# Second layer's token mixing: keys summed against normalised nodes, queries kept in SBUF, two additions moved to GpSimd

## The chip, the cores and the metric

The program runs on one core of a Trainium2 chip. The metric is the device time of one execution in microseconds. A core has five engines with queues of their own: TensorE (matmul, PE in the rows; its weight loads are PEld), VectorE (DVE), ScalarE (ACT), GpSimd (POOL) and SyncE (SP, which here issues DMAs). They run side by side and wait for one another through semaphores only.

## The reference, cut to what matters

The program is a two-layer graph network over 6250 nodes of 256 features. The change lies in the second layer's token mixing, which stands between the projection for the graph attention and the graph attention itself:

```python
x, src, dst = ...                                   # x: 6250 x 256
xn = _layernorm(x, axis=-1)
x = x + _L1_gnn_ref(xn, ...) + _L1_mix_ref(xn[None], L1_mix_W_qkv, L1_mix_b_qkv, L1_mix_W_out, L1_mix_b_out)[0]
...
def _L1_mix_ref(x, W_qkv, b_qkv, W_out, b_out):
    qkv = x @ W_qkv + b_qkv
    q, k, v = jnp.split(qkv, 3, axis=2)
    q = q - jnp.mean(q, axis=2, keepdims=True)
    k = k - jnp.mean(k, axis=2, keepdims=True)
    q2 = q * q
    k2 = k * k
    q2s = jnp.sum(q2, axis=2, keepdims=True)
    k2s = jnp.sum(k2, axis=2, keepdims=True)
    k2 = _l2_normalize(k2 / (k2s + EPS_DIV), axis=-2)      # over the nodes
    q2 = _l2_normalize(q2 / (q2s + EPS_DIV), axis=-1)      # over the features
    kv = jnp.einsum('bnc,bnd->bcd', k2, v)
    t2 = jnp.einsum('bnc,bcd->bnd', q2, kv) / math.sqrt(N)
    attn = v + t2
    return attn @ W_out + b_out
```

## The kernel before, in words

The nodes are padded to 50 tiles of 128 rows. The node features `g.X` (128 x 50 x 256, f32) stay in SBUF for the whole program. The program is a row of phases; between two phases all engines meet at a barrier. Two phases matter here, and in both the tiles go in 25 pairs (buffers u = 0 and 1).

`project1_phase` normalises each tile into `XS`, transposes it on TensorE, stores the transposed tile to DRAM (`g.xT`), multiplies it with the graph weights and stores the projected rows.

`mix1_phase` begins with loads of its weights and a fold: the means over the features are taken out of the query and key weights, and `W_v @ W_out` and `b_v @ W_out + b_out` are computed once, so that `v @ W_out + b_out` (the residual) comes out of the same matmuls as q, k and v. Then a loop over the 25 pairs has these parts:

- `products(i)` (TensorE): per tile four matmuls of 512 columns give 1024 columns, q, k, v and the residual, and one matmul with a row of ones adds the residual's bias.
- `biased(i)` (VectorE): adds the bias to q, k and v from PSUM into `QKV`, one instruction of 768 columns per tile, then adds the residual to `g.X`. Since `QKV` holds v until TensorE has summed it, this waits for `sums` of the pair before (`s_acc`).
- ScalarE squares q and k with row sums, takes the fourth powers and the root; `normed(i)` (VectorE) is a chain of small instructions that ends in four `norm` multiplications; ScalarE squares the normalised keys (`KSQ`) and copies the transposed queries out of PSUM (`QT`).
- `sums(i)` (TensorE): per tile two transposes of the queries, two matmuls that add keys x v into `acc`, two that add the squared keys into `nrm`.

On TensorE the order is products(i+1), then sums(i); on VectorE normed(i), then biased(i+1). SyncE loads the transposed tiles and stores `QT` to DRAM (`g.q1`). After the loop a short tail turns the sums into one 256 x 256 matrix `KW` per feature, and a last loop over the 50 tiles loads the queries back, multiplies them with `KW` and adds the product to `g.X`. f32 matmuls appear in the trace as two records (two passes) each, so that four matmuls read x8. GpSimd has no compute in either phase; it clears the semaphores at a phase's end.

Of the kernel before, what the change touches and what calls it, by code (L numbers as in the profile page):

```python
# [53 lines left out]
def own(nc, name):  # L54

    return f"{name}_{nc.next_id()}"


def done(n):

    return n + 3
# [1962 lines left out]
def project1_phase(nc, g, w):  # L2024


    names = ["s_pre", "s_xs", "s_xtp", "s_xt", "s_pp", "s_pj", "s_as", "s_red"]
    with phase(nc, names, ["s_w", "s_t0", "s_t1", "s_p0", "s_p1"]) as (held, sems):
        s_pre, s_xs, s_xtp, s_xt, s_pp, s_pj, s_as, s_red, s_w, s_t0, s_t1, s_p0, s_p1 = sems
# [14 lines left out]
        with nc.Block() as block:  # L2044
            @block.sync
            def _(sp):
# [6 lines left out]

                def stored(i):
# [16 lines left out]
                stored(LAST)  # L2071
                for s in s_t:
                    sp.wait_ge(s, landed(LAST))
# [5 lines left out]
            def _(dve):  # L2079
# [36 lines left out]
                scores(LAST)  # L2116

# [61 lines left out]
def mix1_phase(nc, g, w):  # L2179


    names = ["s_fold", "s_root", "s_c1", "s_c2", "s_c3", "s_qkvp", "s_qkv", "s_sq", "s_sk", "s_s4", "s_a", "s_r", "s_rt", "s_m", "s_m2", "s_im",
             "s_fac", "s_n", "s_ksq", "s_acc", "s_qtp", "s_qt", "s_zero", "s_out", "s_kt", "s_kw", "s_add", "s_pp"]
    with phase(nc, names, ["s_w", "s_l0", "s_l1", "s_q0", "s_q1", "s_r0", "s_r1"]) as (held, sems):
        (s_fold, s_root, s_c1, s_c2, s_c3, s_qkvp, s_qkv, s_sq, s_sk, s_s4, s_a, s_r, s_rt, s_m, s_m2, s_im, s_fac, s_n,
         s_ksq, s_acc, s_qtp, s_qt, s_zero, s_out, s_kt, s_kw, s_add, s_pp, s_w, s_l0, s_l1, s_q0, s_q1, s_r0,
         s_r1) = sems
        s_l, s_q, s_rl = (s_l0, s_l1), (s_q0, s_q1), (s_r0, s_r1)
# [4 lines left out]
        W = sb("w_qkv", [P, 2, 4 * D])  # L2193
        B = sb("b_qkv", [P, 3 * D])
        WVT = sb("w_v_t", [P, 2, D])
        BV = sb("b_v", [P, 2])
        BO = sb("b_out", [1, D])
        RB = sb("res_bias", [1, D])
        WO = sb("w_out", [P, 2, D])
# [3 lines left out]
        QKV = sb("qkv", [P, 2, 3 * D])  # L2203
# [13 lines left out]
        QT = sb("qt", [P, 2, D])  # L2217
        QL = sb("ql", [P, 2, D])
        KV = sb("kv", [P, 2, D])
        NR = sb("nr", [P, 2])  # L2220
        NI = sb("ni", [P, 2])
        KT = sb("kt", [P, 2, D])
        KW = sb("kw", [P, 2, D])
        pq = held.enter_context(nc.psum_tensor(own(nc, "pq"), [P, 2, 1024], F32))
        acc = held.enter_context(nc.psum_tensor(own(nc, "acc"), [P, 2, D], F32))
        nrm = held.enter_context(nc.psum_tensor(own(nc, "nrm"), [P, 512], F32))
        pr = held.enter_context(nc.psum_tensor(own(nc, "pr"), [P, 2, 512], F32))
        HT = T // 2
        NWT = 16 * 6
        with nc.Block() as block:  # L2230
            @block.sync
            def _(sp):
                for s in (*s_l, *s_q, *s_rl):
                    sp.sem_inc(s, 16)
                sp.dma_start(WVT[:, :, :], w.L1_mix_W_qkv_t[2 * D:3 * D, :].rearrange("(c p) o -> p c o", p=P)).then_inc(s_w, 16)
                sp.dma_start(BV[:, :], w.L1_mix_b_qkv[2 * D:3 * D].rearrange("(c p) -> p c", p=P),
                             allow_slow_non_contiguous=True).then_inc(s_w, 16)
                sp.dma_start(BO[:, :], w.L1_mix_b_out.partition_broadcast(1)).then_inc(s_w, 16)
                sp.dma_start(W[:, :, 0:3 * D], w.L1_mix_W_qkv.rearrange("(c p) o -> p c o", p=P)).then_inc(s_w, 16)
                sp.dma_start(B[:, :], w.L1_mix_b_qkv.partition_broadcast(P)).then_inc(s_w, 16)  # L2240
                sp.dma_start(WO[:, :, :], w.L1_mix_W_out.rearrange("(c p) o -> p c o", p=P)).then_inc(s_w, 16)

                def load(i):
# [5 lines left out]
                def store(i):  # L2249
                    for u in (0, 1):  # L2250
                        n = i * 2 + u
                        sp.wait_ge(s_qt, done(n))
                        sp.dma_start(flat(g.q1, n * P * D, [D, P], [1, D]), QT[:, u, :]).then_inc(s_q[u], 16)

                load(0)
                load(1)
                with sp.Fori(0, HT - 2) as i:
                    load(i + 2)
                    store(i)
                store(HT - 2)  # L2260
                store(HT - 1)
                for s in s_q:
                    sp.wait_ge(s, landed(HT - 1))
                with sp.Fori(0, HT) as i:
                    for u in (0, 1):
                        n = i * 2 + u
                        sp.wait_ge(s_pp, done(n - 2))
                        sp.dma_start(QL[:, u, :], flat(g.q1, n * P * D, [D, P], [1, D])).then_inc(s_rl[u], 16)

# [772 lines left out]
```

## Time and profile before

| what | us |
|---|---|
| median of 3 runs | 5650.28 (5648.9 to 5658.04) |
| profiled execution, its own time | 5668.22 |
| its span, first to last instruction | 5666.4 |
| busy in the span: TensorE / VectorE / GpSimd / ScalarE | 3826.8 / 3381.4 / 2784.1 / 1714.3 |
| mean granted TensorE clock over the span (1 is 2.4 GHz, 0.5 is 1.2 GHz) | 0.782 |

The span is 1.8 us shorter than the profiled execution's own time, which is itself 17.9 us above the median. The shares of the whole span are averages over about a dozen phases with different limits; the two phases above are about 570 us of it (2909 to 3483 us from the span's start).

### The profile page before, as it was taken

The numbers are of one execution on the slowest core, as the hardware profiler recorded it, in microseconds if no ns is written. First come the engines' busy times: TensorE is split into PE (matmuls) and PEld (weight loads), VectorE is DVE, ScalarE is ACT, GpSimd is POOL, SyncE is SP. The second block draws the span as 40 slices with busy tenths as digits, with TensorE's granted clock in tenths as the row PEclk, the third lists the DMA queues.
The fourth block names the chain that finished last, engine by engine and source line by source line (L and its number), as shares of the span: only waits on it lengthen the run. The fifth ranks groups of instructions, "written<-read, shape, count | busy, mean of one in ns | idle before, by whom it ended". The sixth has DMA issues, their size and how long they took to land. (4 is left out here: it accounts for less than half of the span.)

```text
span 5666.4 us, 87580 instructions
## 1 busy us (share of the span) xinstructions
PE 3826.8 (68%) x15238; PEld 2359.7 (42%) x15241; DVE 3381.4 (60%) x8773; ACT 1714.3 (30%) x5346; POOL 2784.1 (49%) x2242
## 2 busy tenths in 40 slices
PE   0667677677999996626937884777777775129990
PEld 0333222223777775514624442444444443116660
DVE  4654566667999996632453333777777777214443
ACT  1233344343333232100012321555555552001110
POOL 1655588687888885030030003777777761330006
PEclk9888888788999998655568998766666765569995
DMA  8455577676767677234232113444444430341114
GB/s 282 77 108 107 107 115 109 105 117 98 105 102 105 100 104 165 78 122 130 85 108 75 38 36 92 117 119 114 114 110 114 113 97 0 148 142 62 63 59 138
DMA packets 439410, 592.32 MB, mean 105 GB/s; under 512 B 67429, under 2 KB 375484, under 8 KB 436661
## 3 DMA queue, kind: packets, MB, share of 16 engines
q0 software_dynamic: 184000, 280.60, 28.5%
q1 hardware_dynamic: 225576, 258.61, 15.0%
q10 hardware_dynamic: 29664, 51.54, 2.4%
q14 instruction: 148, 1.20, 0.1%
q8 instruction: 22, 0.36, 0.0%
HBM read 328.75 MB, written 262.60 MB: 104 GB/s over the span
## 5 line engine op out<-in xcount | busy, mean ns | idle before, releaser
L355 POOL DMA_INDIRECT agg<-rows,idx x880 | 1528.8, 1737 | 502.6 <-ACT rows L333 267.2
L2596 POOL DMA_INDIRECT ring<-projected,ix x880 | 872.1, 991 | 879.6 <-ACT ix L2782 581.4
L2881 PE MATMUL pa<-weighted,one_hot 128*128 128x264 f32 x1760 | 785.1, 583 | 328.2 <-DVE weighted L2722 319.8
L368 PE MATMUL pr<-XN,mt 128*128 x1760 | 664.1, 466 | 21.8 <-issue 0.8
L2881 PEld LDWEIGHTS pa<-weighted,one_hot 128*128 128x128 f32 x1760 | 415.8, 270 | 586.1 <-issue 326.9
L1964 POOL DMA_INDIRECT y_in<-expert_out,expert_row x150 | 143.2, 955 | 854.7 <-PEq L1957 806.1
L339 ACT ACTIVATE mt<-pm 128x128 f32<-128x128 f32 x880 | 241.9, 275 | 755.5 <-PE pm L377 744.7
L2722 DVE TENSOR_TENSOR weighted<-ring,step_weight 128x264 f32<-128x264 f32 x880 | 365.7, 421 | 132.6 <-issue 124.4
L2731 DVE TENSOR_TENSOR XN<-pa,XN 128x264 f32 x880 | 376.4, 428 | 105.3 <-PE pa L2881 71.8
L333 ACT ACTIVATE rows<-pr 128x260 f32<-128x260 f32 x880 | 341.1, 388 | 314.0 <-PE pr L368 269.8
L2811 ACT ACTIVATE one_hot<-distance,ones 128x128 f32<-128x128 f32 x880 | 353.4, 402 | 247.3 <-PE pa L2881 227.0
L1095 PE MATMUL py<-z,WS 128*128 128x256 f32 x1700 | 399.6, 379 | 0.0
L368 PEld LDWEIGHTS pr<-XN,mt 128*128 128x128 f32 x1760 | 299.2, 213 | 126.7 <-issue 99.5
L377 PE MATMUL pm<-same_src,one_hot 128*128 128x128 bf16 x880 | 204.6, 233 | 213.5 <-ACT mt L339 157.1
L2807 ACT ACTIVATE distance<-iota,step_rel 128x128 f32<-128x128 f32 x880 | 341.4, 388 | 1.8
L1095 PEld LDWEIGHTS py<-z,WS 128*128 128x128 f32 x1700 | 322.9, 190 | 45.1 <-DVE z L1000 0.3
L1795 ACT ACTIVATE ha<-hb 128x512 f32<-128x512 f32 (+1 forms) x190 | 89.1, 469 | 795.9 <-DVE hb L1830 792.5
L1900 PE MATMUL ph<-XN,xt 128*128 x760 | 280.3, 529 | 30.8 <-issue 26.0
L915 PE MATMUL acc<-z,v 128*32 128x288 f32 (+1 forms) x1600 | 182.1, 536 | 172.4 <-DVE z L862 172.4
L1890 PE MATMUL px<-ident,xi 128*128 128x128 f32 x380 | 76.5, 338 | 302.9 <-DMA xi<-expert_in 302.9
L1922 PE MATMUL py<-w,ht 128*128 (+1 forms) x1028 | 280.5, 426 | 0.8 <-DVE ht L1854 0.8
L377 PEld LDWEIGHTS pm<-same_src,one_hot 128*128 128x128 bf16 x880 | 86.4, 98 | 454.5 <-issue 421.1
(366 smaller groups left out, 6347.3 us busy)
## 6 DMA issues: line engine op xcount, KB each, us to landing
src_rows<-srows SPq DMA_DIRECT2D x110, 512.0 KB, 4.9
agg<-WS ACTq DMA_DIRECT2D x16, 1625.0 KB, 27.4
agg_in<-agg SPq DMA_DIRECT2D x40, 650.0 KB, 7.3
xi<-expert_in SPq DMA_DIRECT2D x190, 128.0 KB, 2.0
expert_out<-yo ACTq DMA_DIRECT2D x190, 128.0 KB, 1.7
expert_in<-zeros SPq DMA_DIRECT2D x47, 512.0 KB, 5.3
agg<-rows,idx POOLq DMA_INDIRECT x880
ring<-projected,ix POOLq DMA_INDIRECT x880
```

The costliest lines, as they stand in the source:

```text
L333: act.activation(self.R[:, j % BATCH, :], self.pr[:, j % 2, 0:GW], ACT.Copy).then_inc(self.s_rc, 1)
L355: pool.indirect_dma_start(out=self.g.agg[a][:, :], out_offset=bass.IndirectOffsetOnAxis(ap=self.IDX[:, h, j:j + 1], axis=0), in_=self.R[:, ...
L368: pe.matmul(self.pr[:, j % 2, 0:GW], self.MT[:, j % 4, :], cut(self.g.XN, at * GW, [1, GW]), start=True, stop=True).then_inc(self.s_r, 1)
L377: pe.matmul(self.pm[:, 0:P], self.OH[:, j // BATCH, j % BATCH, :], self.S[:, j // BATCH, j % BATCH, :], start=True, stop=True).then_inc(se ...
L1095: last = pe.matmul(py[:, q, 0:M], g.WS[:, q, f, :], Z[:, f, :], start=False, stop=f == PAIRS - 1)
L1922: last = pe.matmul(py[:, u, 0:D], HT[:, u, c * P:(c + 1) * P], cut(W2, e * D + c * NE * D, [1, D]), start=c == 0, stop=c == HC - 1)
L2596: pool.indirect_dma_start(out=RG[:, b, j, :], out_offset=None, in_=flat(g.xp, 0, [XW, NP], [1, XW]), in_offset=bass.IndirectOffsetOnAxis(a ...
L2722: dve.tensor_tensor(out=PR[:, j % 4, :].rearrange("p (h d) -> p h d", d=HW1), in0=cut(RG, (b * U + j) * XW, [HW1, H], [1, HW1]), in1=cut(W ...
L2731: dve.tensor_tensor(out=cut(g.XN, at * AW, [1, AW]), in0=pa[:, j % 4, 0:AW], in1=cut(g.XN, at * AW, [1, AW]), op=ALU.add).then_inc(s_acc, 1)
L2807: act.activation(DF[:, j % 4, :], g.iota[:, :], ACT.Abs, bias=cut(g.rel, k, [1, 1]), scale=-1.0).then_inc(s_df, 1)
L2811: act.activation(OH[:, j % 4, :], DF[:, j % 4, :], ACT.Relu, bias=g.ones[:, 0:1], scale=-1.0).then_inc(s_oh, 1)
L2881: pe.matmul(pa[:, j % 4, 0:AW], OH[:, j % 4, :], PR[:, j % 4, :], start=True, stop=True).then_inc(s_pa, 1)
```

## The change

- Instead of keys x v the loop sums keys x normalised nodes: kv = k2' v = (k2' xn) W_v + (k2' 1) b_v', so v is no longer computed per tile. `project1_phase` keeps each normalised tile, copied by GpSimd into `xs_kept` (128 x 50 x 257, the last column is one). `products` gives 768 columns (q, k, residual) instead of 1024, `biased` handles 512 columns, and it does not wait for the sums any more.
- The residual's bias is broadcast to all rows once and added to `g.X` by GpSimd, a tile at a time, four tiles ahead; the matmul with a row of ones is gone from the loop.
- The squared keys are added up by GpSimd into `k_sq_sum`; the two matmuls into `nrm` are gone from the loop, and TensorE sums over the rows once, after it.
- The transposed queries go to `g.XN` in SBUF; the stores to `g.q1` and the loads back are gone. The last loop is written out for 50 tiles and takes turns over four PSUM places instead of two.
- The six weight loads are issued in `project1_phase`, behind its own two loads, and waited for at its end.
- The tail gets two more transposing matmuls, two more rank-one matmuls for b_v, and two small copies.

The diff, cut to its core:

```diff
@@ project1_phase
+                sp.dma_start(mix.WVT[:, :, :], w.L1_mix_W_qkv_t[2 * D:3 * D, :].rearrange("(c p) o -> p c o", p=P)).then_inc(s_mw, 16)
...
+                sp.dma_start(mix.W[:, :, 0:2 * D], w.L1_mix_W_qkv[:, 0:2 * D].rearrange("(c p) o -> p c o", p=P)).then_inc(s_mw, 16)
+                sp.dma_start(mix.B[:, :], w.L1_mix_b_qkv[0:2 * D].partition_broadcast(P)).then_inc(s_mw, 16)
+                sp.dma_start(mix.WO[:, :, :], w.L1_mix_W_out.rearrange("(c p) o -> p c o", p=P)).then_inc(s_mw, 16)
...
                         dve.wait_ge(s_xtp, done(n - 2))
+                        dve.wait_ge(s_keep, done(n - 2))
                         dve.tensor_scalar(out=XS[:, u, :], ...).then_inc(s_xs, 1)
...
+            @block.gpsimd
+            def _(pool):
...
+                        pool.wait_ge(s_xs, done(n))
+                        pool.tensor_copy(cut(mix.XS, n * (D + 1), [1, D]), XS[:, u, :]).then_inc(s_keep, 1)
@@ mix1_phase
                         dve.wait_ge(s_qkvp, done(n))
-                        dve.wait_ge(s_acc, done(n - 2))
                         dve.wait_ge(s_sk, done(n - 2))
-                        dve.tensor_tensor(out=QKV[:, u, :], in0=pq[:, u, 0:3 * D], in1=B[:, :],
-                                          op=ALU.add).then_inc(s_qkv, 1)
+                        dve.tensor_tensor(out=QK[:, u, :], in0=pq[:, u, 0:2 * D], in1=B[:, :],
+                                          op=ALU.add).then_inc(s_qk, 1)
...
+                        dve.wait_ge(s_res, n + 1)
+                        dve.tensor_tensor(out=x, in0=pq[:, u, 2 * D:3 * D], in1=x, op=ALU.add).then_inc(s_root, 1)
...
-                        act.wait_ge(s_acc, done(n - 2))
+                        act.wait_ge(s_ka, done(n - 2))
                         act.activation(KSQ[:, u, :], NQ[:, u, D:2 * D], ACT.Square).then_inc(s_ksq, 1)
...
-                        act.activation(QT[:, u, :], pr[:, u, 0:D], ACT.Copy).then_inc(s_qt, 1)
+                        act.activation(cut(g.XN, n * D, [1, D]), pr[:, u, 0:D], ACT.Copy).then_inc(s_qt, 1)
...
+            @block.gpsimd
+            def _(pool):
...
+                def residual(n):
+                    pool.tensor_tensor(out=cut(g.X, n * D, [1, D]), in0=cut(g.X, n * D, [1, D]), in1=RBB[:, :],
+                                       op=ALU.add).then_inc(s_res, 1)
+                def squares(n, u):
+                    pool.wait_ge(s_ksq, done(n))
+                    pool.wait_ge(s_ka, done(n - 1))
+                    pool.tensor_tensor(out=KA[:, :], in0=KSQ[:, u, :], in1=KA[:, :], op=ALU.add).then_inc(s_ka, 1)
...
                         for c in (0, 1):
-                            for a, b in ((0, 512), (512, 1024)):
+                            for a, b in ((0, 512), (512, 768)):
...
-                        pe.matmul(pq[:, u, 3 * D:4 * D], g.ones[0:1, 0:P], RB[0:1, :], start=False,
-                                  stop=True).then_inc(s_qkvp, 1)
...
-                        pe.wait_ge(s_ksq, done(n))
                         for c in (0, 1):
-                            pe.matmul(acc[:, c, :], NQ[:, u, D + c * P:D + (c + 1) * P], QKV[:, u, 2 * D:3 * D],
-                                      start=False, stop=False)
-                        for c in (0, 1):
-                            last = pe.matmul(nrm[:, c:c + 1], KSQ[:, u, c * P:(c + 1) * P], g.ones[:, 0:1],
-                                             start=False, stop=False)
+                            last = pe.matmul(acc[:, c, 0:X1], NQ[:, u, D + c * P:D + (c + 1) * P],
+                                             cut(mix.XS, n * X1, [1, X1]), start=False, stop=False)
...
+                pe.wait_ge(s_ka, done(T - 1))
+                for c in (0, 1):
+                    last = pe.matmul(pq[:, 0, c:c + 1], KA[:, c * P:(c + 1) * P], g.ones[:, 0:1], start=True, stop=True)
...
-                with pe.Fori(0, HT) as i:
-                    for u in (0, 1):
-                        n = i * 2 + u
-                        pe.wait_ge(s_rl[u], landed(i))
-                        pe.wait_ge(s_add, done(n - 2))
+                for n in range(T):
+                    if n >= 4:
+                        pe.wait_ge(s_add, n - 3)
+                    for c in (0, 1):
+                        last = pe.matmul(out_of(n), cut(g.XN, n * D + c * P, [1, P]), KW[:, c, :], start=c == 0, stop=c == 1)
```

How it stands on TensorE inside the loop over the pairs, before: the second tile of products(i+1) and the first tile of sums(i) (a row gives the line of that kernel, the instruction, out<-in and the shape).

```order
L2444 MATMUL pq<-w_qkv,xt 128x512 x4
L2447 MATMUL pq<-res_bias,ones 128x256
L2453 ISA
L2454 REGISTER_ALU
L2456 MATMUL pr<-ident,norm 128x128 x2
L2460 MATMUL acc<-qkv,norm 128x256 x2
L2463 MATMUL nrm<-ones,k_sq 128x1 x2
```

And the same place of the changed kernel:

```order
L2475 MATMUL pq<-w_qk_fold,xt 128x512
L2475 MATMUL pq<-w_qk_fold,xt 128x256
L2475 MATMUL pq<-w_qk_fold,xt 128x512
L2475 MATMUL pq<-w_qk_fold,xt 128x256
L2482 ISA
L2483 REGISTER_ALU
L2485 MATMUL pr<-ident,norm 128x128 x2
L2488 ISA
L2488 MATMUL acc<-xs_kept,norm 128x257 x2
```

Two of the four product matmuls have half the columns, and the matmuls into `nrm` and with the row of ones are not there.

On GpSimd, between the opening of the mixing phase and its end, the kernel before has no row; the changed one has these (`res_bias_all` is the bias on all rows, `k_sq` the squared keys of a tile):

```order
L2430 TENSOR_TENSOR X<-X,res_bias_all 128x256 x4
L2440 UNCONDITIONAL_BRANCH
L2440 ISA
L2430 TENSOR_TENSOR X<-X,res_bias_all 128x256
L2434 REGISTER_ALU
L2435 REGISTER_ALU
L2436 TENSOR_TENSOR k_sq_sum<-k_sq,k_sq_sum 128x256
L2430 ISA
L2430 TENSOR_TENSOR X<-X,res_bias_all 128x256
L2436 TENSOR_TENSOR k_sq_sum<-k_sq,k_sq_sum 128x256
```

Four additions are issued ahead of the loop, and per pair two more and two additions of squared keys, each of the latter behind a wait for ScalarE's `KSQ` of that tile.

## Rows read from the trace of the kernel before

**Rows 1.** Busy time by stretch: length, PE, PEld, DVE, ACT, POOL, granted clock, DMA share, GB/s

```profile
3038.00:3376.00 338.00, 298.79 (x980) 158.60 (x978) 128.56 (x545) 113.00 (x446) 0.00 (x0) 0.96 0.12 37
3376.00:3395.00 19.00, 14.43 (x36) 9.49 (x36) 4.02 (x15) 1.78 (x5) 0.00 (x0) 0.55 0.09 29
3395.00:3483.00 88.00, 55.48 (x200) 33.95 (x200) 21.22 (x50) 0.00 (x0) 0.00 (x0) 1.00 0.24 72
```

**Rows 2.** Waits of the loop over the pairs: total us, times, longest

```profile
DVE qkv L2303 <- PE nrm L2463: 174.5, 48, 8.0
```

**Rows 3.** Timeline of TensorE, one pair: start us, us, instruction, idle before and releaser

```profile
3155.99 3.67 PE L2444 MATMUL pq<-w_qkv,xt 128*128 128x512 f32 x8 [1.47 <-DVE X L2308]
...
3159.59 0.69 PE L2447 MATMUL pq<-res_bias,ones 1*128 1x256 f32 x2
...
3160.22 3.70 PE L2444 MATMUL pq<-w_qkv,xt 128*128 128x512 f32 x8
...
3164.47 0.44 PE L2456 MATMUL pr<-ident,norm 128*128 128x128 f32 x2
...
3164.75 1.03 PE L2460 MATMUL acc<-qkv,norm 128*128 128x256 f32 x4
...
3165.61 0.50 PE L2463 MATMUL nrm<-ones,k_sq 128*128 128x1 f32 x4
...
3165.98 0.41 PE L2456 MATMUL pr<-ident,norm 128*128 128x128 f32 x2
...
3169.07 3.67 PE L2444 MATMUL pq<-w_qkv,xt 128*128 128x512 f32 x8 [1.47 <-DVE X L2308]
```

**Rows 4.** Timeline of VectorE: residual added to X, first and last pair

```profile
3049.13 0.75 DVE L2308 TENSOR_TENSOR X<-pq,X 128x256 f32<-128x256 f32 x2
...
3373.02 0.74 DVE L2308 TENSOR_TENSOR X<-pq,X 128x256 f32 x2
```

**Rows 5.** Busy time of TensorE and granted clock in two microseconds of the loop

```profile
3077.00:3079.00 2.00, 2.00 (x3) 0.50 0.00 0
```

**Rows 6.** Timeline of ScalarE and VectorE in the loop, parts of one pair

```profile
3154.15 0.42 ACT L2391 ACTIVATE squares<-qkv 128x256 f32<-128x256 f32 x1 [0.41 <-DVE qkv L2303]
...
3156.44 0.40 ACT L2397 ACTIVATE fourth<-squares 128x256 f32<-128x256 f32 x1
...
3158.68 1.14 DVE L2346 TENSOR_SCALAR norm<-squares,fac 128x256 f32<-128x256 f32 x4
...
3165.03 0.38 ACT L2411 ACTIVATE qt<-pr 128x256 f32<-128x256 f32 x1 [4.76 <-PE pr L2456]
```

**Rows 7.** Timeline of the mixing phase's start: first load issued, fold, first products

```profile
3019.94 0.40 SPq L2235 DMA_DIRECT2D w_v_t<-in_L_mix_W_qkv_t_dram  x1
...
3028.93 1.22 DVE L2275 TENSOR_REDUCE mean_w<-w_qkv 128x4 f32<-128x1024 f32 x1 [12.89 <-DMA w_out<-in_L_mix_W_out_dram]
...
3037.31 6.03 PE L2444 MATMUL pq<-w_qkv,xt 128*128 128x512 f32 x8
```

**Rows 8.** Last loop, TensorE by line: busy us, mean ns, idle before and releasers

```profile
L2491 PE MATMUL pr<-kw,ql 128*128 128x256 f32 x200 | 55.5, 403 | 30.5 <-DMA ql<-q_t 28.8 <-DVE kw L2371 1.1
```

**Rows 9.** Timeline of the last loop: its first eight passes and its last addition

```profile
3395.03 1.99 PE L2491 MATMUL pr<-kw,ql 128*128 128x256 f32 x8 [1.07 <-DVE kw L2371]
...
3480.06 0.42 DVE L2378 TENSOR_TENSOR X<-pr,X 128x256 f32 x1 [1.10 <-PE pr L2491]
```

**Rows 10.** GpSimd additions and copies elsewhere: duration ns min/median/max, first and last start

```profile
L680 POOL TENSOR_TENSOR X<-X,res_bias x50: 715/746/1705, 142.1 to 177.9; 128x256 f32 x50
...
L1566 POOL COPY XN<-xs x100: 395/402/535, 2366.9 to 4830.4; 128x256 f32 x100
```

**Rows 11.** A VectorE instruction with two SBUF inputs: duration ns min/median/max

```profile
L297 DVE TENSOR_TENSOR one_hot<-iota_b,step_rel x110: 1205/1214/22104, 142.3 to 2178.4; 128x1024 bf16<-128x1024 bf16 x110
```

**Rows 12.** Timeline of VectorE while those additions run

```profile
149.98 0.94 DVE L547 TENSOR_TENSOR qkv<-pq,b_qkv 128x768 f32<-128x768 f32 x1
...
157.64 22.10 DVE L297 TENSOR_TENSOR one_hot<-iota_b,step_rel 128x1024 bf16<-128x1024 bf16 x1
```

More of the change, by code:

```diff
@@ L2021, with mix1_weights, sb, project1_phase @@
 DIV_EPS, NORM_EPS = 1e-7, 1e-12
[L2024 to L2029, printed above, removed]
+def mix1_weights(nc, g, held):
+    def sb(name, shape):
+        return held.enter_context(nc.sbuf_tensor(own(nc, name), shape, F32))
+    m = Bag()
+    m.W = sb("w_qk_fold", [P, 2, 3 * D])
+    m.B = sb("b_qk", [P, 2 * D])
+    m.WVT = sb("w_v_t", [P, 2, D])
+    m.BV = sb("b_v", [P, 2])
+    m.BO = sb("b_out", [1, D])
+    m.WO = sb("w_out", [P, 2, D])
+    m.XS = sb("xs_kept", [P, T, D + 1])
+    return m
+def project1_phase(nc, g, w, mix):
+    names = ["s_pre", "s_xs", "s_xtp", "s_xt", "s_pp", "s_pj", "s_as", "s_red", "s_keep"]
+    with phase(nc, names, ["s_w", "s_mw", "s_t0", "s_t1", "s_p0", "s_p1"]) as (held, sems):
+        s_pre, s_xs, s_xtp, s_xt, s_pp, s_pj, s_as, s_red, s_keep, s_w, s_mw, s_t0, s_t1, s_p0, s_p1 = sems
         s_t, s_p = (s_t0, s_t1), (s_p0, s_p1)
@@ L2232, in _ @@
             def _(sp):
-                for s in (*s_l, *s_q, *s_rl):
+                for s in s_l:
                     sp.sem_inc(s, 16)
[L2235 to L2243, printed above, removed]
+                with sp.Fori(0, HT) as i:
                     for u in (0, 1):
@@ L2364, in _ @@
                 for c in (0, 1):
-                    last = dve.tensor_scalar(out=KV[:, c, :], in0=acc[:, c, :], scalar1=NR[:, c:c + 1], scalar2=None,
+                    last = dve.tensor_scalar(out=KV[:, c, :], in0=acc[:, c, 0:X1], scalar1=NR[:, c:c + 1], scalar2=None,
                                              op0=ALU.mult)
@@ L2409, in _ @@
                         act.wait_ge(s_qtp, done(n))
[L2410 to L2412 removed]
+                        act.activation(cut(g.XN, n * D, [1, D]), pr[:, u, 0:D], ACT.Copy).then_inc(s_qt, 1)
                 act.wait_ge(s_out, 1)
                 act.activation(NR[:, :], NR[:, :], ACT.Sqrt, bias=g.zero[:, 0:1]).then_inc(s_out, 1)
+            @block.gpsimd
+            def _(pool):
+                pool.sem_inc(s_ka, 1)
+                pool.memset(KA[:, :], 0.0).then_inc(s_ka, 1)
+                pool.wait_ge(s_rb, 1)
+                def residual(n):
[5 more added lines that the diff above has]
+                    pool.tensor_tensor(out=KA[:, :], in0=KSQ[:, u, :], in1=KA[:, :], op=ALU.add).then_inc(s_ka, 1)
+                for n in range(AHEAD):
+                    residual(n)
+                with pool.Fori(0, (T - AHEAD) // 2) as i:
+                    for u in (0, 1):
+                        residual(i * 2 + u + AHEAD)
+                        squares(i * 2 + u, u)
+                for n in range(T - AHEAD, T):
+                    squares(n, n % 2)
             @block.tensor
             def _(pe):
[L2418 removed]
+                for s in (s_qkvp, s_acc, s_qtp):
                     pe.sem_inc(s, 2)
                 def zero(start, stop):
[L2422 to L2426 removed]
+                    for b in (0, 1):
+                        last = pe.matmul(acc[:, b, :], g.zrow[0:1, 0:P], g.zrow[0:1, :], start=start, stop=stop)
+                    last.then_inc(s_zero, 1)
                 for m in (0, 1):
@@ L2430, in _ @@
                 for c in (0, 1):
-                    last = pe.matmul(nrm[0:1, 0:D], BV[:, c:c + 1], WO[:, c, :], start=c == 0, stop=c == 1)
+                    last = pe.matmul(acc[0:1, 0, 0:D], BV[:, c:c + 1], WO[:, c, :], start=c == 0, stop=c == 1)
                 last.then_inc(s_fold, 1)
                 pe.wait_ge(s_c3, 2)
+                pe.matmul(pr[:, 0, 0:D], g.ones[0:1, 0:P], RB[0:1, :], start=True, stop=True).then_inc(s_fold, 1)
                 zero(True, False)
@@ L2476, in _ @@
                     for d in (0, 1):
-                        last = pe.transpose(pr[:, d, c * P:(c + 1) * P], KV[:, c, d * P:(d + 1) * P], g.ident[:, :])
+                        pe.transpose(pr[:, d, c * P:(c + 1) * P], KV[:, c, d * P:(d + 1) * P], g.ident[:, :])
+                    last = pe.matmul(pq[0:1, 1, c * P:(c + 1) * P], KV[:, c, D:X1], g.ident[:, :], start=True, stop=True)
                 last.then_inc(s_kt, 1)
```

141 lines of the change are left out of this document (62 added, 79 removed).

## The prediction

> **What bounds the kernel now.** I first cut the stretch from 3019 to 3483 us into its parts by the table of busy time by stretch [rows 1]. In the loop over the pairs TensorE is busy for 299 of 338 us at a clock of 0.96, while VectorE and ScalarE work for 129 and 113 and GpSimd for nothing: TensorE sets the pace, with holes. The holes are in the timeline of one pair [rows 3]: its products begin at 3155.99 and the next pair's at 3169.07, a period of 13.08 us, and each begins after a wait of 1.47 us for VectorE's addition of the residual to X. That addition is late because the bias addition before it is late, and the waits say for whom: 174.5 us in 48 waits for the matmuls into `nrm` [rows 2], the end of the sums. So in each pair products, sums, bias addition and residual addition stand in a row, although VectorE has time to spare. The first and the last residual addition are 323.89 us apart [rows 4], which is 24 periods of 13.08 (313.9) and 10.0 more. Six of the 24 periods are longer, by 1.7 us each: the two microseconds behind one of the waits ran at the granted clock of 0.50, 1.2 GHz [rows 5]; the loop's 0.96 instead of 1 is these stretches. In the last loop TensorE is busy for 55 of 88 us at full clock [rows 1] and waits 28.8 us for the queries' loads [rows 8]. Ahead of the loop, VectorE and TensorE start the fold at 3028.93, when the last weights land, 9.0 us after SyncE issued the first load at 3019.94 [rows 7].
>
> **The change part by part.**
>
> *The period of the loop.* All from one pair [rows 3]. (a) The products of a tile are eight passes from 3155.99 to 3159.59, 0.45 each. Four of them get half the columns: 4 x 0.225 = 0.9 less, 1.8 per pair. (b) The bias matmul takes 3159.59 to 3160.22, 0.63, twice: 1.26. (c) The matmuls into `nrm` take 3165.61 to 3165.98, 0.37, twice: 0.74. (d) The wait of 1.47 goes if nothing else is late. 13.08 - 1.8 - 1.26 - 0.74 - 1.47 = 7.81. The column of ones makes the passes into `acc` 257 columns instead of 256; I count nothing for it.
>
> *Is anything else late at 7.8?* Count from TensorE's start of products(i+1). They take 13.08's 8.48 (3155.99 to 3164.47) less 1.8 and 1.26, so 5.4. The transposes of sums(i) begin at 5.4 for the first tile and 1.14 later (0.28 and 0.86) for the second, at 6.6. ScalarE's copy of the second tile's queries starts 0.56 after its transposes, as at 3165.03, and takes 0.38 [rows 6]: to 7.5. Then it is free to square the next pair, 0.3 before the period ends. Four squares of 0.42 take 1.7; from the fourth powers at 3156.44 to the end of the four `norm` multiplications at 3158.68 + 1.14 are 3.4 [rows 6]. So a pair is normalised 4.8 into the next period, before its transposes are due at 5.4. VectorE then adds the first bias (512 columns lie between 0.37 for half of an X addition pair [rows 4] and 0.94 for 768 [rows 12]; I take 0.7) to 5.5, the second from 5.8, when the products are out, to 6.5, and the first residual to 6.9. TensorE could go on at 7.1 and comes at 7.8. There are 0.7 us of slack, and the wait has no successor. Without a wait I expect no stretch of half clock either, since the low clock came behind the waits. Likeliest period 7.8; the bounds are 7.4 (the 256-column passes at the 0.215 of the `acc` passes, and no seams between groups) and 8.6 (ten per cent more). From first to last residual addition: 24 x 7.8 = 187 instead of 323.9, **-136.7**, bounds -146 and -117.
>
> *GpSimd's additions.* The same instruction, X plus a broadcast row of 256 columns, runs in the first layer: 0.746 us median, 1.705 at most [rows 10]. Four per pair are 3.0 us (6.8 at the worst), under 7.8. They come in a burst: the squared keys release two, and the two residuals go between and behind them, until the next pair's keys. The keys' squares end about 5.0 after the squares of that pair begin, so the burst covers 4.9 to 7.9 on that clock, when VectorE does bias and residual additions, with one input in PSUM. Such an instruction took 0.94 us in the middle of GpSimd's stream [rows 12], not longer than elsewhere. VectorE's chain up to `norm` lies ahead of the burst. I count nothing; the cover is the 0.7 us of slack. The residuals are four tiles ahead, so VectorE's new wait for them is met.
>
> One rule of the Trainium skill speaks against this part: its page "GPSIMD Engine Reference" (sections "Key points" and "Engine selection") says that GpSimd shares its SBUF interfaces with VectorE, in conflict with VectorE instructions that have two SBUF inputs or run in a two-port mode, and that elementwise additions belong on VectorE, being about twice as slow on GpSimd. The trace agrees on both counts, 0.746 here against about 0.4 on VectorE, and the 22.10 us of the first rival below. By the rule alone one would put the additions on VectorE's path; by the rows they fit beside it.
>
> *The start.* The loads move into the projection phase: the fold begins 9.0 earlier [rows 7]. Added are a copy of one row (as an X addition, 0.4) and the broadcast matmul with its copy (two passes, about 1.0 at half clock). The first products get shorter: they start at half clock (eight passes in 6.03), so the four halved passes save 1.7 on the first tile and 0.9 on the second, and the two bias matmuls 1.3. 1.4 - 9.0 - 3.9 = **-11.5**. In the projection phase the loads may hold up the first stores behind them: between nothing and the 9.0 that they took. I take **+1**, near nothing, since the first tile has to be normalised and transposed before there is a store. The 50 copies by GpSimd (0.402 each [rows 10]) finish within their pair; VectorE's wait for the copy two tiles back costs nothing.
>
> *The tail.* From the last residual addition at 3373.02 to the first pass of the last loop at 3395.03 are 22.0 us [rows 4, 9], mostly at half clock (0.55 [rows 1]). ScalarE now begins the last pair's squares later relative to that addition (7.5 against 6.5 in the count above, where before they began ahead of it): +1.8. At half clock the `nrm` groups save 2 x 0.74, the sum over `k_sq_sum` costs about 1.0, the column matmuls 0.9, the small copy 0.4, the rank-one matmuls 1.7. Sum **+4.3**, bounds 2 and 8.
>
> *The last loop.* It takes 3395.03 to 3480.48, 85.5 us [rows 9]. Eight passes take 1.99 with about 0.4 of drain, so 0.227 a pass and 0.91 a tile; 50 tiles 45.5 and 1.3 behind. With the queries in SBUF and four places nothing else is due; VectorE needs 0.42 a tile [rows 9]. **-38.7**, bounds -40 and -34. The 50 stores and loads of queries go with it; they were hidden in the first loop.
>
> *Sum:* -136.7 - 11.5 + 1 + 4.3 - 38.7 = -181.6. The profiled span of 5666.4 would become 5484.8 (execution 5486.6); the median of the runs lies 17.9 below the profiled execution, so I set it off against the median: 5650.28 - 181.6 = **5469 us**. With all lower bounds 5456, with all upper ones 5502 (project phase 9, tail 8).
>
> **The rivals.**
>
> *GpSimd holds up VectorE's chain.* For it: in the first layer one VectorE instruction with two SBUF inputs took 22.10 us instead of 1.21 and ended when GpSimd's stream did (start 157.64, last addition started 177.9) [rows 10 to 12]. VectorE's small multiplications have two SBUF inputs. Against: the stream is here cut into bursts of 3.0 us, off the chain. Were an instruction of the chain held for a whole burst, 3.0 less 0.7 of slack makes 2.3 a pair, 55 in all: 5524. Chance 8%.
>
> *Another wait in place of the old one.* If the round trip ScalarE, VectorE, TensorE is 2.2 us longer than in my count (0.7 of slack used up), TensorE again waits 1.5 a pair: period 9.3, +36, 5505. For it: the trip has many semaphores; against: each step was read with its wake-up. 6%.
>
> *The half clock stays.* If every period has one stretch of 1.7 us lost, 24 x 1.7 = 41: 5510. Against: the last loop has longer holes and the clock 1.00 [rows 1]. 5%.
>
> *The written-out last loop is no faster*, its waits being VectorE's and not the loads': 5508. Against: the releaser named is the load [rows 8], and VectorE's work is half of TensorE's. 4%.
>
> *Slower than before:* GpSimd becomes the bound of the loop. It decides when the period is 181.6 / 24 = 7.6 longer than forecast, 15.4, so at 3.8 us per addition, held by VectorE's reads. The longest seen is 1.705. At 4.0 us: period 16, 5650 + 15 = 5665. 2%.
>
> **How the numbers follow.** My forecast has 75%, the rivals 25. The range reaches from the sum's lower bounds, with some room, to the second and fourth rival: 5450 to 5508; outside are the first and third rival and the slower case, 15%. Within 0.2% is about what a measurement of this kernel can tell from no change, 11 us; no case ends there: 1%. Faster 97%, slower 2%.
>
> **What would show it.** The period between residual additions 7.8 with no wait of TensorE for VectorE; granted clock 1.0 in the loop; GpSimd's additions about 0.75; VectorE's wait for sums gone; fold 9 us earlier; last loop 47 us. It is wrong if VectorE's `norm` chain shows instructions stretched beside GpSimd's, if TensorE waits for the queries' copy or the loads of tiles, or if the low clock returns.

## The result, and the profile after

The changed kernel takes 5436.71 us (median of 4 runs, 5424.57 to 5445.9) against 5654.16 for the kernel before on the same chip: 0.9609 of the time, 95% interval 0.9595 to 0.9623, some 217 us less. The forecast was 5469, range 5450 to 5508: the direction was right, the gain that was forecast was 36 us too small. The profiled execution has a span of 5431.1 us.

Busy time by stretch of the changed kernel: start (from SyncE's first load of the mixing to VectorE's first residual addition), loop, tail, last loop, and the graph attention behind it, which the change does not touch. The columns are those of [rows 1].

```profile
3001.52:3019.94 18.42, 16.32 (x34) 8.09 (x34) 6.36 (x16) 1.29 (x5) 3.44 (x5) 0.69 0.08 21
3019.94:3195.34 175.40, 174.84 (x666) 116.71 (x667) 111.95 (x530) 106.22 (x427) 64.50 (x93) 1.00 0.12 35
3195.34:3219.81 24.47, 16.66 (x48) 9.20 (x46) 6.38 (x29) 5.05 (x20) 1.81 (x3) 0.68 0.00 1
3219.81:3266.13 46.32, 45.85 (x200) 39.63 (x200) 21.23 (x50) 0.00 (x0) 0.00 (x0) 0.95 0.00 0
3270.35:4416.90 1146.55, 783.24 (x2096) 443.52 (x2097) 857.54 (x2860) 652.74 (x1945) 864.97 (x879) 0.72 0.43 117
```

In the loop TensorE is now busy for 174.84 of 175.40 us at full clock, where [rows 1] had 299 of 338 at 0.96. The same 24 periods took 323.89 us [rows 4]: **-148.5**. Start -10.8, the projection ahead of it +1.1, tail +2.5, last loop -39.1: -194.8 in all that the change touches.

The last stretch answers to this one of the kernel before, same code and same data:

```profile
3485.10:4654.40 1169.30, 814.37 (x2097) 472.02 (x2097) 862.06 (x2860) 652.13 (x1945) 871.13 (x880) 0.68 0.42 115
```

It is **22.7 us shorter**, with a granted clock of 0.72 instead of 0.68. The rest of the difference of the two spans, 235.3 us, is -19.5 ahead of the touched phases and some +2 behind them, around that stretch. The 19.5 is chance between executions, as the next two profiles show; the 22.7 comes back in them.

TensorE's timeline of one pair of the changed kernel, which answers to [rows 3] (the view ends inside its last row):

```profile
3101.26 5.32 PE L2475 MATMUL pq<-w_qk_fold,xt 128*128 128x512 f32 x16
3106.42 0.38 PE L2485 MATMUL pr<-ident,norm 128*128 128x128 f32 x2
3106.64 1.03 PE L2488 MATMUL acc<-xs_kept,norm 128*128 x4
3107.50 0.38 PE L2485 MATMUL pr<-ident,norm 128*128 128x128 f32 x2
3107.72 1.03 PE L2488 MATMUL acc<-xs_kept,norm 128*128 x4
3108.59 1.88 PE L2475 MATMUL pq<-w_qk_fold,xt 128*128 128x512 f32 x5
```

The period, from one start of the products to the next, is 7.33 us (forecast 7.81), and no row names a wait. Products of a pair take 5.16 (counted 5.4), sums 2.17 (counted 2.4).

### The profile page after: what moved, and what is told of

Its sections match the earlier page's. It is cut to its first block and busy times, and to the rows that moved or that the text cites. A ratio compares the mean times of both kernels' runs of the same rounds, so it can differ in the third digit from the quotient of the medians.

```text
span 5431.1 us, 86827 instructions
## 1 busy us (share of the span) xinstructions
PE 3664.3 (67%) x14954; PEld 2292.5 (42%) x14955; DVE 3365.2 (62%) x8775; ACT 1713.2 (32%) x5347; POOL 2865.8 (53%) x2394
## 5 line engine op out<-in xcount | busy, mean ns | idle before, releaser
L2910 PE MATMUL pa<-weighted,one_hot 128*128 128x264 f32 x1760 | 755.3, 556 | 337.7 <-DVE weighted L2751 326.4
L2910 PEld LDWEIGHTS pa<-weighted,one_hot 128*128 128x128 f32 x1760 | 389.1, 256 | 603.6 <-issue 319.2
L2760 DVE TENSOR_TENSOR XN<-pa,XN 128x264 f32 x880 | 376.5, 428 | 83.1 <-PE pa L2910 58.0
```

Source lines behind the costliest of these rows:

```text
L2760: dve.tensor_tensor(out=cut(g.XN, at * AW, [1, AW]), in0=pa[:, j % 4, 0:AW], in1=cut(g.XN, at * AW, [1, AW]), op=ALU.add).then_inc(s_acc, 1)
L2910: pe.matmul(pa[:, j % 4, 0:AW], OH[:, j % 4, :], PR[:, j % 4, :], start=True, stop=True).then_inc(s_pa, 1)
```

## The experiments

Times are medians; ratios are to the kernel before on the same chip, and they, not the medians, compare runs from different chips, where the kernel before took 5652 to 5663 us. "The stage" is the graph attention behind the mixing, first gather to last; its length is from one profiled execution of each run. Loop lengths run from the first to the last of the 50 residual additions: 175.8 us in the changed kernel.

**Both kernels again.**

> The kernel before, unchanged, profiled a second time. The profile after has the graph attention of the second layer 22.7 us shorter (first ring load to last 1146.6 against 1169.3 us) at a granted clock of 0.73 against 0.68, although the change touches nothing in it. Theory A, chance: that stage varies between executions of one program, so this profile may lie anywhere between 1140 and 1175, its length going with its clock. Theory B, the change causes it (a tensor in DRAM less, or what ran ahead of it): this profile gives 1166 to 1172 and a clock of 0.68 again.

> The changed kernel, unchanged, profiled a second time and timed more often. Theory A (chance): the graph attention of the second layer is anywhere between 1140 and 1175 us, and the touched stretches repeat within 1 us each: loop 148.5 less than before, start 10.8 less, last loop 39.2 less. Theory B (the change causes it): 1144 to 1149 us at a clock of 0.73 again. The difference of medians should come out near 217 us by B; by A near 195 plus or minus 15, with single runs scattered over some 20 us.

Before: 5662.47 (a single execution), stage 1166.5 at a granted clock of 0.69. Changed: 5438.33, 0.9604 (0.9591 to 0.9617), stage 1143.7 at 0.72. The projections of the two begin within 0.5 us of each other (first normalisation at 2908.75 and 2908.25), so the 19.5 was chance. From there to the stage's first gather they take 573.9 and 376.2 us, -197.7; the stage makes -22.8, the rest +1.1 behind it. The stage's gain repeats (-22.7, then -22.8): theory A, that the gain is chance, falls.

**What shortens the stage: three wrong ideas.** The freed tensor's address:

```
+    g.q1 = nc.dram_tensor("q1_t", [NP * D], F32)
```

> The changed kernel with the tensor in DRAM that the change took away (the queries, 6.5 MB) declared again, and not used, so that every later tensor has the address of before. Theory B1, the addresses of the rows that the second graph attention gathers decide its time: it goes back to 1166 to 1172 us, and the whole to about 5455. Theory A, chance, or B2, what ran ahead decides: 1140 to 1175, no different from the changed kernel's own runs (a median within 8 us of them).

5441.39, 0.9619 (0.9605 to 0.9633), stage 1138.4: not the addresses. Then the moment of entry, by VectorE fills at the end of the mixing (two in the changed kernel, three in the one before):

```
                 dve.wait_ge(s_add, T)
+                dve.memset(SQ[:, :, :], 0.0)
+                dve.memset(J4[:, :, :], 0.0).then_inc(s_add, 1)
+                dve.wait_ge(s_add, T + 1)
```

> The changed kernel with two more VectorE fills of tiles no longer used (1536 columns, about 1.4 us by the 0.912 us of a fill of 1024 columns) at the end of the mixing, so that the second graph attention starts 1.4 us later against the last work of TensorE. In the profiles of before that stage takes 1169 and 1167 us, in those of the changed kernel 1147, 1144 and 1138: the turns of 20.4 to 21 us are the same, but of before's turns every third from the 21st on takes 23.5 us, of the changed kernel's only some, from the 30th or later. Theory E, the moment at which the stage starts against the rise and fall of TensorE's granted clock decides from which turn the long turns repeat: another start gives another length, 1150 to 1175 here, and the whole 5445 to 5465. Rival C, the length scatters in any case without regard to the start, or is set by something else that the change did: 1138 to 1150 again and about 5439.

> The kernel before with three VectorE fills (2560 columns, about 2.3 us) at the end of the mixing. Theory E: the second graph attention, otherwise 1167 to 1169 us, becomes shorter, 1138 to 1155, and the whole about 5645, in spite of the 2.3 us of work added. Rival C: 1165 to 1172 again and a whole of about 5664.

Changed and late: 5452.76, 0.9626 (0.9612 to 0.964), stage 1159.4. Before and late: 5667.02, 1.0005 (0.9996 to 1.0013), stage 1169.1. The first half of the theory held and the second did not; the fills had also lengthened VectorE's program. So the next pair adds idle waits alone, for what has already come, this line four times:

```
+                dve.wait_ge(s_add, T)
```

> The changed kernel with four more waits of VectorE at the end of the mixing, all for what has already come, so that only its program is four instructions longer ahead of the second graph attention. In the kernel with the sums waited for, VectorE stood idle for 5.4 us once in three turns of that stage (17 times, at the return of its loop), against 4.6 in the changed kernel and 4.5 before, and its stage of 1164.8 us is longer than its clock of 0.72 would lead one to expect. Theory P, where VectorE's program lies decides that gap: it grows to 5.2 to 5.6 us here, the stage to 1150 to 1170, the whole to 5445 to 5460. Rival: the gap stays 4.4 to 4.8 and the stage 1136 to 1150.

> The kernel before with the same four idle waits of VectorE ahead of the second graph attention. All three profiles of before and its late variant have that stage at 1166 to 1169 us, all six of the changed kernel and its variants at 1138 to 1165. Theory P, the place of the program decides: gap and stage change, and if the lock of the turns to the clock hangs on that gap, the stage may come out anywhere from 1140 to 1185. Rival, something the change did decides it: 1164 to 1172 and the whole within 5 us of before.

Changed: 5436.85, 0.9611 (0.9598 to 0.9624), the stage in its profile 1159.9. Before: 5657.24, 0.9999 (0.999 to 1.0009), stage 1163.7. VectorE's idle gap at the return of the stage's loop did not grow as theory P had it (4.7 us in the mean, 4.6 in the changed kernel), and the medians did not move. The profiled execution of the changed kernel with four waits is the slowest of its five (5453.03, the others 5432.79 to 5441.24), so its 1159.9 is not typical of that kernel; VectorE's waits in it are shown below.

**What shortens the stage: VectorE's program.** The changed kernel writes its last loop out, 50 waits and 50 additions on VectorE. So ninety idle waits went on VectorE and TensorE at the same place of the kernel *before*, then on each alone (VectorE's are shown):

```
                 dve.wait_ge(s_add, done(T - 1))
+                for _ in range(90):
+                    dve.wait_ge(s_add, done(T - 1))
```

> The kernel before with 90 idle waits at the end of the mixing on VectorE and on TensorE, all for what has already come, 2 to 5 us of work: its programs become longer ahead of the second graph attention by about as much as the changed kernel's written-out last loop makes them. Theory P, the length of the programs ahead decides how that stage's turns lie against the clock: 1138 to 1160 us in place of 1164 to 1169, and the whole 5 to 25 us less. Rival, something else of the change (or the data it leaves behind) decides: 1163 to 1170, the whole 2 to 6 us more.

> The kernel before with the 90 idle waits on VectorE alone, at the end of the mixing. With them on VectorE and TensorE the second graph attention fell from 1166 to 1140.5 us and the whole by 28.6. Theory V, VectorE's longer program does it (it has the loop whose return leaves the engine idle for 4.5 us once in three turns): again 1135 to 1150 here and the whole 15 to 30 us under before. Theory T, TensorE's does it: 1163 to 1170 here and the whole 1 to 5 us over before.

> The kernel before with the 90 idle waits on TensorE alone. Theory T: the second graph attention takes 1135 to 1150 us and the whole is 15 to 30 us under before. Theory V: 1163 to 1170 and the whole as before, within 5 us.

Both: 5623.19, 0.9953 (0.994 to 0.9965), stage 1140.5. VectorE alone: 5635.2, 0.9956 (0.9941 to 0.997), stage 1147.7. TensorE alone: 5667.49, 1.0011 (1.0002 to 1.002), stage 1169.1. Ninety waits for nothing on VectorE make the kernel before some 24 us faster. A later entry into the stage is not the reason: its first gather comes 4.62 us after the mixing's last addition in the kernel before, 9.01 with VectorE's waits and 8.04 with TensorE's. The stage with VectorE's waits, then with TensorE's:

```profile
3473.80:4621.50 1147.70, 786.15 (x2096) 446.08 (x2097) 857.98 (x2860) 652.75 (x1945) 860.15 (x879) 0.72 0.44 117
```

```profile
3479.40:4648.50 1169.10, 809.73 (x2097) 467.99 (x2097) 861.96 (x2860) 652.02 (x1945) 867.00 (x880) 0.68 0.43 115
```

VectorE's idle time in the stage shows what moves (total us, times, longest; "issue" is idle time that waits for nothing the profile shows). The kernel before:

```profile
DVE weighted L2722 <- issue: 121.8, 52, 4.9
...
DVE XN L2731 <- issue: 5.9, 18, 0.7
```

The changed kernel:

```profile
DVE weighted L2751 <- issue: 123.5, 52, 5.1
...
DVE XN L2745 <- issue: 1.5, 6, 0.5
...
DVE XN L2760 <- issue: 1.4, 2, 0.7
```

Before with 90 waits on VectorE, and the changed kernel with four:

```profile
DVE weighted L2724 <- issue: 122.9, 52, 4.9
...
DVE XN L2718 <- issue: 3.5, 14, 0.4
...
DVE XN L2733 <- issue: 0.7, 1, 0.7
```

```profile
DVE weighted L2755 <- issue: 132.4, 69, 5.2
```

Small gaps of some 0.3 us, up to one in each of the 18 rounds of the stage's loop (a round is three turns), fall at other instructions in these four profiles: at the additions to `XN` (L2731) in the kernel before, mostly at the rescaling of `XN` (L2745, L2718) in the two short cases, and as 17 more ahead of `weighted` with four waits added. Directly this is 3 us between the two kernels (5.9 against 1.5 + 1.4). The other 20 or so go with the granted clock (0.68 and 0.72): from one return of the loop to the next, the last eight rounds of the kernel before take 64.8 to 65.0 us, one like the other, and the same rounds of the changed kernel 62.2 to 64.7. How the place of a gap could bring that about is not settled.

Three things limit what this shows. No run gives the changed kernel a VectorE program of the old length, so that its own 22.7 us come from there is inferred from the kernel before. The gaps are not fixed by the program: the changed kernel's second profile has 13 at L2745, 3.6 us in all, and none at L2760, with a stage of 1143.7. And length is not the only thing that moves the stage. Eight profiles with VectorE's program as in the changed kernel, or one wait longer, give 1138.4 to 1146.6 in six, but 1153.9 in the two below whose edits are on TensorE and on GpSimd alone (the one-row matmul put back, and the addition set beside the norms), in both an execution that is the slowest or second slowest of its kernel's four. So one program's stage also scatters by some 15 us between executions.

**The wait put back.**

```
                         dve.wait_ge(s_qkvp, done(n))
+                        dve.wait_ge(s_acc, done(n - 2))
```

> The changed kernel with one wait put back: VectorE's bias addition again waits for the sums of two tiles earlier, which it no longer needs. My theory: the row products, sums, bias, residual stands again, TensorE waits about 1.5 us per pair for the residual addition, the period goes from 7.32 to 8.6 to 9.0 us and the low clock comes back in some pairs: 35 to 50 us in all. Rival 1: the wait was removed but what paid was the shorter sums and products alone, so the period stays within 0.2 us of 7.32 and the time within 5 us. Rival 2: every pair gets a stretch at half clock, period over 10, 65 us or more.

5491.74, 0.9705 (0.969 to 0.972): some 53 us more than the changed kernel on the same chip, over the 35 to 50 expected. TensorE's products of two pairs in a row (the view ends inside the second):

```profile
3105.36 5.40 PE L2476 MATMUL pq<-w_qk_fold,xt 128*128 128x512 f32 x16 [1.21 <-DVE X L2318]
...
3114.13 4.11 PE L2476 MATMUL pq<-w_qk_fold,xt 128*128 128x512 f32 x12 [1.21 <-DVE X L2318]
```

Period 8.77, as expected; the loop is 211.0 us, 35.2 more. Rivals 1 and 2 fall. But the clock stayed at 1.00 in spite of 24 waits, where I had the low clock come back. The other 18 us are the stage, 1164.8, and VectorE's gap at the return of its loop, 5.4 us in place of 4.6, 17 times, makes 14 of them. VectorE's program is longer by four waits, but with four idle waits at the mixing's end the gap was 4.7; so its length alone does not explain this, and the cause stays open. The row of these gaps:

```profile
DVE weighted L2752 <- issue: 137.1, 52, 5.8
```

**The one-row matmul put back**, with zeros:

```
+                        pe.matmul(pq[:, u, 2 * D:3 * D], g.ones[0:1, 0:P], g.zrow[0:1, 0:D], start=False,
+                                  stop=True).then_inc(s_qkvp, 1)
```

> The changed kernel with the one-row matmul put back behind each tile's products, with a row of zeros (GpSimd still adds the bias), so that only TensorE's time for it is added. By the prediction it costs its own 0.63 us per tile: period 7.32 + 1.26 = 8.58, 24 x 1.26 = 30 us in all. By my reading of the two profiles (the products of a pair are 5.16 us, 0.24 less than counted) the matmul also opens a gap behind it, 0.75 per tile: period 8.8, 36 us. Rival: TensorE has slack that takes it, period under 8.

5487.83, 0.9682 (0.9663 to 0.97). The loop takes 213.9 us, 38.1 more in 48 tiles: 0.79 us per tile, not the 0.63 that stands in [rows 3] from its start to the next instruction's. TensorE has no slack; the rival falls. By the ratios the whole is 41 to 44 us over the changed kernel. TensorE's timeline of one pair shows where the 0.79 comes from:

```profile
3125.92 2.74 PE L2475 MATMUL pq<-w_qk_fold,xt 128*128 128x512 f32 x8
3128.59 0.69 PE L2477 MATMUL pq<-zrow,ones 1*128 1x256 f32 x2
3129.22 2.85 PE L2475 MATMUL pq<-w_qk_fold,xt 128*128 128x512 f32 x8
3131.99 0.69 PE L2477 MATMUL pq<-zrow,ones 1*128 1x256 f32 x2
3132.62 0.44 PE L2486 MATMUL pr<-ident,norm 128*128 128x128 f32 x2
```

The row itself is 0.63 from start to start. But the products beside it take 2.67 and 2.77, where a tile of the changed kernel has 2.58 (5.16 / 2), and the transposes behind it 0.27 instead of 0.22: 0.33 more per pair, outside the instruction that causes it.

**GpSimd's additions doubled.** Behind each of its four additions of a pair stands one more whose result nobody reads. The results go to two tiles that are no longer needed, since a buffer of their own (4096 bytes per partition) did not fit into the SBUF that was left (2368).

```
+                def extra(j):
+                    pool.tensor_tensor(out=(WVT, WO)[j // 2][:, j % 2, :], in0=RBB[:, :], in1=RBB[:, :], op=ALU.add)
```

> The changed kernel with GpSimd's additions doubled: behind each of its four additions of a pair stands another of the same size whose result nobody reads. At 0.73 us each they are 5.9 of the 7.32 us of a period, so GpSimd works beside nearly all of VectorE's chain of small multiplications, norms included. My theory, no conflict worth counting: VectorE's operations keep their lengths within 10 per cent (norm 0.35, X addition 0.41), the period stays 7.3 to 7.5, the loop within 5 us of the changed kernel's 175.7. Rival, GpSimd and VectorE hold each other up where both read SBUF twice: VectorE's multiplications or GpSimd's additions stretch to 1 us and more, the period goes to 8.5 to 10, the loop 30 to 65 us longer.

5439.44, 0.9616 (0.9601 to 0.9631), loop 175.7: no cost. Yet one VectorE operation was stretched threefold, `a<-sums`, first in the changed kernel, then here (duration ns min/median/max):

```profile
L2323 DVE TENSOR_SCALAR a<-sums x50: 157/169/171, 3020.6 to 3198.2; 128x2 f32<-128x2 f32 x50
```

```profile
L2323 DVE TENSOR_SCALAR a<-sums x50: 156/531/660, 3028.9 to 3206.4; 128x2 f32<-128x2 f32 x50
```

That is outside the 10 per cent of my theory, which expected no conflict, and it cost nothing: TensorE is busy for 174.84 us of the loop, as in the changed kernel. The doubled stream still ended ahead of the norms, against my expectation. So, in the changed kernel, one addition of 512 columns was released just when they begin:

```
+                    pool.wait_ge(s_fac, done(i * 2 + 2))
+                    pool.tensor_tensor(out=WVT[:, :, :], in0=B[:, :].rearrange("p (c d) -> p c d", d=D),
+                                       in1=B[:, :].rearrange("p (c d) -> p c d", d=D), op=ALU.add)
```

> The changed kernel with one more GpSimd addition per pair, of 512 columns (1.2 to 1.5 us by 0.62 to 0.73 us for 256), released when the factors of the next pair's first tile stand, so that it lies beside the four norm multiplications of VectorE (0.35 us each, 1.14 in all), which the burst of the changed kernel ends before. With the additions doubled VectorE's operation on the sums, of 128x2 elements, took 0.53 to 0.64 us in place of 0.17 and ended with a GpSimd addition; the other small operations kept their lengths. Theory H, one operation of that kind on VectorE waits until GpSimd's running addition ends: the first norm takes 1.2 to 1.6 us, the residual addition to X comes about 1 us later, TensorE has some 0.5 us of slack and waits about 0.5 us per pair: period 7.6 to 8.0, loop 7 to 16 us longer. Rival N, no hold: norms 0.35 us, period 7.3, loop 175.7.

5454.15, 0.9644 (0.963 to 0.9659), loop 188.5, 12.8 more: theory H. By the ratios the whole is 20 to 23 us over the changed kernel, some 8 either way; what is over 12.8 is not in the loop. GpSimd's addition with the residual addition behind it, and VectorE's four norms beside them, together and the first two one by one:

```profile
3102.84 1.04 POOL L2445 TENSOR_TENSOR w_v_t<-b_qk 128x512 f32<-128x512 f32 x1 [3.26 <-DVE fac L2347]
3103.83 0.77 POOL L2430 TENSOR_TENSOR X<-X,res_bias_all 128x256 f32 x1
```

```profile
3102.91 2.37 DVE L2355 TENSOR_SCALAR norm<-squares,fac 128x256 f32<-128x256 f32 x4
...
3102.91 1.12 DVE L2355 TENSOR_SCALAR norm<-squares,fac 128x256 f32<-128x256 f32 x1
...
3103.94 0.81 DVE L2355 TENSOR_SCALAR norm<-squares,fac 128x256 f32<-128x256 f32 x1
```

And TensorE in the same pair:

```profile
3099.23 5.32 PE L2478 MATMUL pq<-w_qk_fold,xt 128*128 128x512 f32 x16
3104.88 0.43 PE L2488 MATMUL pr<-ident,norm 128*128 128x128 f32 x2 [0.33 <-DVE norm L2355]
...
3107.11 5.32 PE L2478 MATMUL pq<-w_qk_fold,xt 128*128 128x512 f32 x16
```

The norms take 2.37 us instead of 1.14. Two of the four are held: the first takes 1.12 instead of 0.35, beside GpSimd's 1.04, and the second 0.81, beside the residual addition that this edit puts behind it. Each ends within some 0.2 us of the GpSimd instruction beside it. The period is 7.88, 0.55 more; 1.23 - 0.55 leaves 0.68 of slack, and the prediction had 0.7.

**Loads and places.** The weight loads issued at the start of the mixing again; and two places instead of four for the last loop's results (`out_of(n)` gives `pr[:, n % 2, 0:D]`, wait for the addition two tiles back):

> The changed kernel with the six weight loads issued again at the start of the mixing. My theory: the start (first load to first residual addition, 18.4 us in the changed kernel from the same moment) becomes 27 to 28.5 us, the projection ahead of it gets back 1 us: 7 to 9 us in all. Rival: the loads could hide behind what else the start waits for, under 3 us.

> The changed kernel with two places for the results of the last loop in place of four; the queries still come from SBUF. My theory, the loads of the queries made the old last loop slow: TensorE needs 0.88 us per tile, the addition that frees a place is over 1.7 us after its tile began, so two places are just enough: the last loop 46 to 50 us, against 46.3. Rival, the wait was for VectorE's additions and the places cured it: 60 to 85 us with two places.

Loads late: from the projection's first normalisation to the loop's first residual addition 133.5 us, against 126.5 and 126.1 in the two profiles of the changed kernel: 7.0 to 7.4, the lower edge of what was expected. The whole, 5436.26, 0.9625 (0.9611 to 0.9639), lies 9 to 12 us above the changed kernel's 0.9609 and 0.9604, but the intervals overlap, and the stage scatters by as much; it does not settle it. Two places: last loop 43.6 us from first to last addition, as with four (43.7); 5436.66, 0.9612 (0.9593 to 0.9631). So it was not the places that slowed the old last loop; its waits name the loads [rows 8]. Writing the loop out was not tested by itself.

## Why the prediction came out too high

- **What failed: what lies outside the touched phases was taken to keep its time.** The sum had terms for the projection and the mixing alone and was set off against the median; the stage behind them stood at nothing, without a reason, and no rival held such an effect. It came out 22.7 and 22.8 us shorter. The touched phases as measured (-194.8) would have given 5650.28 - 194.8 = 5455.5, inside the range; the stage took the time below it. In the kernel before, 90 idle waits on VectorE bring such a gain; that the changed kernel's longer VectorE program is what brings it here is likely and not shown, and why the program ahead moves the stage stays open.
- **The loop, -136.7 forecast, -148.5 measured, past the bound of -146.** The mechanism was right: TensorE set the pace and its wait is gone. The wait (d), 1.47 x 24 = 35.3, measured 35.2 when the wait for the sums was put back; that the two are so close is in part luck, since the hole named there is 1.21 a pair. The bias matmul (b) was mis-sized: 0.79 a tile, not 0.63, 7.9 us over the loop. What is left of the 12, some 4 us, lies with halved passes and `nrm` (a, c) and was not measured apart. I had read the bias matmul's price as the distance from its start to the next one's; the 0.33 a pair by which its neighbours are longer came on top.
- **The low clock** is gone (1.00), as forecast, 10 us. My reason for it, that it came behind waits, is not borne out: 24 waits of 1.21 us brought none. What waits of 1.47 would do in the changed loop was not run.
- **Start -10.8 (forecast -11.5), projection +1.1 (+1), tail +2.5 (+4.3), last loop -39.1 (-38.7):** right, within the bounds where bounds were given. Two slips of the sum change nothing: by [rows 7] the first tile's halved passes save 4 x 6.03 / 16 = 1.5 at the start, not 1.7, and the upper bounds add up to 5505, not 5502.
- **GpSimd's burst** lies at 3106.15 to 3108.94 in the pair shown, 0.73 us per addition (forecast 0.75), ahead of it the norms, as the count said. The first rival's mechanism exists: set beside the norms, one more addition per pair made them 2.37 us instead of 1.14. The Trainium skill, page "GPSIMD Engine Reference", section "Key points", has GpSimd share its SBUF interfaces with VectorE; the trace agrees, with 2.37 us for 1.14. But a norm was held for one GpSimd instruction, not for a whole stream like the 22.10 us of [rows 12]. It was the place of the burst, beside the additions from PSUM, that kept the price at nothing, and not its shortness: doubled, it cost nothing either. The other rivals (another wait, half clock, last loop no faster, GpSimd as the bound) did not come.

## What to carry to other kernels

A stage that an edit does not touch can gain or lose as much as a small edit brings: profile it too, more than once, and try idle waits ahead of it before a gain of half a per cent is put down to the edit. Where an engine is the bound, read the price of a small instruction from a run with and without it; its start-to-start time leaves out what it does to the next group. GpSimd took elementwise work off the busy path at no cost here because its bursts fall where VectorE works from PSUM; released beside VectorE's SBUF-to-SBUF multiplications, the same kind of work holds them up, here by one GpSimd instruction at a time.

## What the runs showed of the hardware

- Ninety idle waits on VectorE ahead of a stage that they do not touch made a kernel 0.4% faster (0.9956), the stage 1147.7 us in place of 1166 to 1169; on TensorE they did nothing (1.0011, 1169.1).
- A VectorE multiplication with one tile from SBUF was held up by a running GpSimd addition (1121 ns at most against 354), and a 128x2 operation with one input as well (531 against 169 ns in the median), while the additions from PSUM kept theirs (X addition 414 ns in the median beside GpSimd's doubled stream, and 414 in the kernel before, where GpSimd stands still).
- A loop with a 1.21 us hole in each period of 8.77 kept the granted clock at 1.00; the old one, with 1.47 in 13.08, had 0.96.
